# Score products for maxima over 32 rows, two heads in two row groups of TensorE's array

**Profiler page.** How to read it: one execution, slowest core, us unless ns; L and a number is a source line. 1 busy time by engine, 2 the same in 40 slices (tenths; PEclk the granted TensorE clock), 3 DMA queues, 4 the chain that set the end, 5 groups by cost and what they waited for, 6 DMA issues and landing times.

```text
span 682.7 us, 12214 instructions
## 1 busy us (share of the span) xinstructions
PE 604.9 (89%) x3764; PEld 324.1 (47%) x3764; DVE 480.3 (70%) x1083; ACT 433.3 (63%) x836; POOL 343.0 (50%) x477
## 2 busy tenths in 40 slices
PE   3559969988998999997799999979999999999886
PEld 1224333445653455433354674546555566555221
DVE  6799966865785789876655799656647856669822
ACT  3624646865695786865566666745857676766755
POOL 6288865876437534567370633742363432213450
PEclk9957996998899999999897999989999999999988
DMA  7173223436254434527181556353555455641110
GB/s 248 62 251 118 79 76 91 145 116 193 68 173 129 143 95 133 156 86 214 43 242 61 165 174 197 111 169 128 160 165 170 133 156 163 199 118 48 33 48 16
DMA packets 67231, 90.03 MB, mean 132 GB/s; under 512 B 6880, under 2 KB 54112, under 8 KB 66656
## 3 DMA queue, kind: packets, MB, share of 16 engines
q1 hardware_dynamic: 63072, 80.87, 38.4%
q0 software_dynamic: 4096, 8.40, 4.2%
HBM read 66.04 MB, written 22.81 MB: 130 GB/s over the span
## 4 chain that ended last, share of the span: by engine, by line
PE 46%; another core or an unknown queue 5%; DVE 4%; ACT 4%; issue 2%; SPq 1%; DMA 0%; POOL 0%; ACTq 0%; POOLq 0%; DVEq 0%
PE pv_ps L666 10%; PE slot L653 9%; PE slot L613 8%; PE slot L636 8%; PE slot L626 5%; ACT probsT L802 3%; DVE mx L1048 3%; PE slot L674 1%; PE slot L593 1%; PE slot L645 1%; PE slot L558 1%; SPq L489 0%; DMA parts_hbm<-parts 0%; SPq L490 0%
## 5 line engine op out<-in xcount | busy, mean ns | idle before, releaser
L1048 DVE TENSOR_REDUCE mx<-slot 128x1 f32<-128x512 f32 x512 | 323.4, 683 | 121.1 <-PE slot L636 71.1
L802 ACT ACTIVATE probsT<-slot 128x512 f32<-128x512 f32 x512 | 273.9, 604 | 95.8 <-PE slot L653 57.4
L636 PE MATMUL slot<-k_stack,q_stack 72*128 72x512 bf16 x512 | 170.4, 402 | 17.2 <-ACT probsT L802 5.8
L653 PE MATMUL slot<-q_stack,k_stack 75*128 75x512 bf16 x512 | 166.3, 393 | 18.4 <-DVE mx L1048 10.6
L666 PE MATMUL pv_ps<-probsT,v 128*32 128x512 f32 x1024 | 131.8, 635 | 0.0
L1165 POOL TENSOR_TENSOR hid<-th,up 128x512 f32<-128x512 f32 (+2 forms) x56 | 71.3, 1278 | 82.7 <-DVE th L911 76.0
L653 PEld LDWEIGHTS slot<-q_stack,k_stack 75*128 75x128 bf16 x512 | 48.5, 99 | 101.1 <-issue 42.2
L636 PEld LDWEIGHTS slot<-k_stack,q_stack 72*128 72x128 bf16 x512 | 49.7, 101 | 93.7 <-issue 42.2
L1172 POOL TENSOR_SCALAR mx_neg<-mx 128x16 f32<-128x16 f32 x32 | 8.9, 279 | 153.1 <-DVE mx L1048 125.3
L1153 POOL DMA_INDIRECT yg<-ys_hbm,index x64 | 62.0, 969 | 32.6 <-issue 16.8
L1142 POOL DMA_INDIRECT xs_hbm<-xn,index x64 | 63.0, 984 | 20.6 <-issue 17.7
(11 more groups left out here) (138 smaller groups left out, 602.7 us busy)
## 6 DMA issues: line engine op xcount, KB each, us to landing
wbuf<-in_experts SPq DMA_DIRECT2D x46, 544.0 KB, 4.9
q_stack<-parts_hbm SPq DMA_DIRECT2D x32, 288.0 KB
k_stack<-parts_hbm SPq DMA_DIRECT2D x96, 96.0 KB
wbuf<-in_experts SPq DMA_DIRECT2D x62, 128.0 KB, 2.1
parts_hbm<-parts SPq DMA_DIRECT2D x16, 384.0 KB
xg<-xs_hbm SPq DMA_DIRECT2D x24, 256.0 KB, 3.1
ys_hbm<-ys SPq DMA_DIRECT2D x24, 256.0 KB, 4.2
xs_hbm<-probsT SPq DMA_DIRECT2D x2, 2048.0 KB, 7.4
```

The costliest lines, as they stand in the source:

```text
L636: nc.tensor.matmul(ps[:, 0:N], q_stack[0:STACK, h, j * P:(j + 1) * P], k_stack[0:STACK, h, :], start=True, stop=True).then_inc(slot_full, 1)
L653: nc.tensor.matmul(ps[:, 0:N], k_stack[0:STACK + MAXROWS, h, j * P:(j + 1) * P], q_stack[:, h, :], start=True, stop=True).then_inc(slot_fu ...
L802: nc.scalar.activation(probsT[:, k % PROBS, a, :], ps[:, 0:N], ACT.Exp, scale=SCALE).then_inc(slot_free, 1)
L1048: nc.vector.tensor_reduce(mx[:, g, u // J, u % J:u % J + 1], ps[:, 0:N], AXIS.X, ALU.max)\
```

**Starting point.**

- measured, three runs: 681.13, 686.51, 686.6 us (median 686.51)
- profiled execution, its own time: 684.51 us
- span of the profile: 682.7 us
- mean granted clock of TensorE: 0.933 of full
- PE busy: 604.9 us (89%)
- PE weight loads busy: 324.1 us (47%)
- DVE busy: 480.3 us (70%)
- ACT busy: 433.3 us (63%)
- POOL busy: 343.0 us (50%)
- maxima on DVE (L1048), 512 of 683 ns: 323.4 us
- moved by DMA: 90.03 MB, 132 GB/s

**Computes.**

```python
def _L0_attn_ref(x, Wq, bq, Wk, bk, Wv, bv, Wo, bo, qn_w, kn_w):
    ...
    Q = _rmsnorm(Q, qn_w)
    K = _rmsnorm(K, kn_w)
    scores = jnp.einsum('bhqd,bhkd->bhqk', Q, K) / jnp.sqrt(jnp.float32(HD))
    attn = jax.nn.softmax(scores.astype(jnp.float32), axis=-1).astype(Q.dtype)
    out = jnp.einsum('bhqk,bhkd->bhqd', attn, V)
    ...
x = L0_attn_x
xn = _layernorm(x, axis=-1)
x = x + _L0_attn_ref(xn, ...) + _L0_ffn_ref(xn, ...)
xn = _layernorm(x, axis=-1)
x = x + _L1_attn_ref(xn, ...) + _L1_ffn_ref(xn, ...)
return x
```

**Patch.** The M products read 32 rows instead of 72: the upper and middle parts of Q against the upper and middle parts of K, four part products in place of nine. The first two heads of a group use rows 0 to 31 of the stacks, the last two rows 96 to 127, where the diff puts a second copy of those rows. The order of the 16 M stages of a group goes by pair_of, which alternates between a head of the first half and one of the second, so that two M stages in a row lie in different row groups. The rows of the stacks are reordered so that the 32 rows stand first. The E products still read 75 rows, with all nine part products. The stacks of a group are read in nine transfers instead of four: six in stage RF, for which M waits, and three in the new stage RG, for which E waits. The lists of all engines and the list of slots are new; their stages are the same but for RG.

```diff
@@ -78,6 +78,12 @@
     return ((r % 2) * NB[r // 2] + b) % WBUF[r // 2]
 
 
+def pair_of(u):
+
+    a, j = u // (2 * J) + HG // 2 * (u % 2), u // 2 % J
+    return a, j
+
+
 def norm_by(A):
 
     return "POOL" if A else "DVE"
@@ -87,78 +93,81 @@
          "SD", "SG", "SU", "UU", "VG", "XG", "XT"}
 ORDER = {
     "PE": """
-XT QV4 XT SG SU SG SU QK2 QV4 RK XT M8 QK M4 QK M8 QV M2 SD NT M6 QV XT QV2 M2 E M E6 M E M E5 PV E NT E M2 E SD
-M4 PV M4 E2 M2 E2 AT M E4 M2 E M3 PV E M2 E2 QK M QK M QV E M E M2 NT E QV M2 E QV M2 PV M4 AT E5 QV E M2 E M2
-E2 NT E M PV M E2 M2 E M E2 M E XG M4 E GU E4 XG PV E M E2 GU E RK NT E XG PV M E2 SG E3 SU GU M DN E2 XG M2 E2
...
+XT QV4 SG SU XT QK2 QV SG QV3 SU SD M4 RK M QK2 XT QV M3 QV M4 QV M4 QV SD M6 NT M8 XT M2 E3 M2 E3 M E2 M3 E4 M
+NT M2 E PV M E M2 E2 M4 PV M4 E3 M E5 M3 QK E4 PV E M2 NT QK AT M2 QV E3 M QV2 M2 PV M3 E3 QV M E2 M E3 M3 E2 NT
+E M E PV E4 M XG AT M2 XG PV M2 E3 GU E2 M E RK M E2 M GU E PV E2 XG E2 NT SG E2 SU M2 DN XG AT E GU M2 E M PV E
...
-ZERO PW RF3 ZERO RF WL4 NT WL PW WL2 NT WL RF WL4 NT WL3 RF WL XL2 NT WL XL WL2 XL WL NT PW XL RF XL WL XL YS2
-WL7 RF NT YS2 WL2 XL WL RF WL NT XL YS WL6 YS XL WL RF WL XL YS NT YS WL6 NT RF WL3 XL2 RF PW WL2 NT YS2 RF XL
...
+PW ZERO RF RG RF RG ZERO RF NT RG WL PW RF NT RG WL RF WL3 NT RG WL6 XL2 RF NT WL2 XL WL4 RG PW WL3 XL RF NT WL
+XL RG XL YS WL2 RF WL3 YS WL RG NT YS WL XL2 YS RF WL6 RG WL XL2 NT WL4 YS2 WL XL WL RF YS NT YS WL3 RG XL PW RF
...
@@ -191,7 +200,7 @@
         return [(kind, A, g, j, a) for A in seqs for g in range(G) for j in range(J) for a in range(HG)]
     if kind == "PV":
         return [(kind, A, g, p) for A in seqs for g in range(G) for p in range(PAIRS)]
-    if kind in ("RF", "MP", "NT", "PO", "AT"):
+    if kind in ("RF", "RG", "MP", "NT", "PO", "AT"):
         return [(kind, A, g) for A in seqs for g in range(G)]
     if kind == "OUT":
         return [(kind, s) for s in range(B)]
@@ -300,8 +309,8 @@
         rms = sb("rms", [P, J * 2, H])
         qk = sb("qk", [P, 2, N])
         parts = sb("parts", [P, 2, 3, N], BF16)
-        q_stack = sb("q_stack", [STACK + MAXROWS, H, N], BF16)
-        k_stack = sb("k_stack", [96, H, N], BF16)
+        q_stack = sb("q_stack", [P, H, N], BF16)
+        k_stack = sb("k_stack", [P, H, N], BF16)
         v = sb("v", [P, 2, J, VROW])
         mx = sb("mx", [P, G, HG, J])
         mx_neg = sb("mx_neg", [P, J, HG])
@@ -382,6 +391,7 @@
         parts_done = sem("parts_done")
         parts_out = [sem(f"{a}_parts_out") for a in "qk"]
         stack_in = [sem(f"stack_in{g}") for g in range(G)]
+        rest_in = [sem(f"rest_in{g}") for g in range(G)]
         v_done = sem("v_done")
         mxp_done = sem("mxp_done")
         mx_in = [sem(f"mx_in{g}") for g in range(G)]
@@ -460,20 +470,35 @@
                         sp.wait_ge(parts_done, 2 * A + a + 1)
                         sp.dma_start(hbm["parts"][A, a].rearrange("k p t -> p k t"), parts[:, a])\
                           .then_inc(parts_out[a], 16)
-                elif kind == "RF":
+                elif kind in ("RF", "RG"):
                     A, g = stage[1:]
-                    if A >= 1:
+                    if A >= 1 and kind == "RF":
                         sp.wait_ge(p_used, ((A - 1) * G + g + 1) * PAIRS)
-                    heads = slice(g * HG, (g + 1) * HG)
-                    q_rows = hbm["parts"][A, 0].rearrange("k (d h) t -> (k d) h t", h=H)[:, heads, :]
-                    k_rows = hbm["parts"][A, 1].rearrange("k (d h) t -> d k h t", h=H)[:, :, heads, :]
-                    sp.wait_ge(parts_out[0], 16 * (A + 1))
-                    sp.dma_start(q_stack[0:STACK, heads, :], q_rows.unsqueeze(1).broadcast_to([3 * HD, 3, HG, N]))\
-                      .then_inc(stack_in[g], 16)
-                    sp.wait_ge(parts_out[1], 16 * (A + 1))
-                    for b in range(3):
-                        sp.dma_start(k_stack[b * 3 * HD:(b + 1) * 3 * HD, heads, :], k_rows)\
+                    heads, upper = slice(g * HG, (g + 1) * HG), slice(g * HG + HG // 2, (g + 1) * HG)
+                    q_rows = hbm["parts"][A, 0].rearrange("k (d h) t -> (k d) h t", h=H)
+                    k_rows = hbm["parts"][A, 1].rearrange("k (d h) t -> k d h t", h=H)
+                    if kind == "RF":
+                        sp.wait_ge(parts_out[0], 16 * (A + 1))
+                        sp.dma_start(q_stack[0:48, heads, :], q_rows[0:16, heads].unsqueeze(0).broadcast_to([3, 16, HG, N]))\
                           .then_inc(stack_in[g], 16)
+                        sp.dma_start(q_stack[96:P, upper, :],
+                                     q_rows[0:16, upper].unsqueeze(0).broadcast_to([2, 16, HG // 2, N]))\
+                          .then_inc(stack_in[g], 16)
+                        sp.wait_ge(parts_out[1], 16 * (A + 1))
+                        for b in range(2):
+                            sp.dma_start(k_stack[b * 16:(b + 1) * 16, heads, :],
+                                         k_rows[b, :, heads].unsqueeze(0).broadcast_to([2, HD, HG, N]))\
+                              .then_inc(stack_in[g], 16)
+                            sp.dma_start(k_stack[96 + b * 16:96 + (b + 1) * 16, upper, :],
+                                         k_rows[b, :, upper].unsqueeze(0).broadcast_to([2, HD, HG // 2, N]))\
+                              .then_inc(stack_in[g], 16)
+                    else:
+                        sp.dma_start(k_stack[32:48, heads, :], k_rows[2, :, heads].unsqueeze(0).broadcast_to([2, HD, HG, N]))\
+                          .then_inc(rest_in[g], 16)
+                        sp.dma_start(q_stack[48:STACK, heads, :],
+                                     q_rows[16:24, heads].unsqueeze(0).broadcast_to([3, HD, HG, N])).then_inc(rest_in[g], 16)
+                        sp.dma_start(k_stack[48:STACK, heads, :], k_rows.rearrange("k d h t -> (k d) h t")[:, heads, :])\
+                          .then_inc(rest_in[g], 16)
                 elif kind == "NT":
                     A, g = stage[1:]
                     sp.wait_ge(*emptied(stage))
@@ -631,9 +656,11 @@
                 elif kind == "M":
                     A, g, u = stage[1:]
                     if u == 0:
-                        pe.wait_ge(stack_in[g], 64 * (A + 1))
-                    h, j = g * HG + u // J, u % J
-                    nc.tensor.matmul(ps[:, 0:N], q_stack[0:STACK, h, j * P:(j + 1) * P], k_stack[0:STACK, h, :],
+                        pe.wait_ge(stack_in[g], 96 * (A + 1))
+                    a, j = pair_of(u)
+                    h = g * HG + a
+                    rows = slice(96, P) if a >= HG // 2 else slice(0, 32)
+                    nc.tensor.matmul(ps[:, 0:N], q_stack[rows, h, j * P:(j + 1) * P], k_stack[rows, h, :],
                                      start=True, stop=True).then_inc(slot_full, 1)
                 elif kind == "NT":
                     A, g = stage[1:]
@@ -649,8 +676,10 @@
                     A, g, j, a = stage[1:]
                     if j == 0 and a == 0:
                         pe.wait_ge(mx_in[g], 16 * (A + 1))
+                        pe.wait_ge(rest_in[g], 48 * (A + 1))
                     h = g * HG + a
-                    nc.tensor.matmul(ps[:, 0:N], k_stack[0:STACK + MAXROWS, h, j * P:(j + 1) * P], q_stack[:, h, :],
+                    nc.tensor.matmul(ps[:, 0:N], k_stack[0:STACK + MAXROWS, h, j * P:(j + 1) * P],
+                                     q_stack[0:STACK + MAXROWS, h, :],
                                      start=True, stop=True).then_inc(slot_full, 1)
                 elif kind == "PV":
                     A, g, p = stage[1:]
@@ -1045,7 +1074,8 @@
                 elif kind == "M":
                     A, g, u = stage[1:]
                     ve.wait_ge(*filled(stage))
-                    nc.vector.tensor_reduce(mx[:, g, u // J, u % J:u % J + 1], ps[:, 0:N], AXIS.X, ALU.max)\
+                    a, j = pair_of(u)
+                    nc.vector.tensor_reduce(mx[:, g, a, j:j + 1], ps[:, 0:N], AXIS.X, ALU.max)\
                         .then_inc(slot_free, 1)
                 elif kind == "AT":
                     A, g = stage[1:]
```

More of the change, by code:

```diff
@@ L89 @@
     "PE": """
-XT QV4 XT SG SU SG SU QK2 QV4 RK XT M8 QK M4 QK M8 QV M2 SD NT M6 QV XT QV2 M2 E M E6 M E M E5 PV E NT E M2 E SD
-M4 PV M4 E2 M2 E2 AT M E4 M2 E M3 PV E M2 E2 QK M QK M QV E M E M2 NT E QV M2 E QV M2 PV M4 AT E5 QV E M2 E M2
-E2 NT E M PV M E2 M2 E M E2 M E XG M4 E GU E4 XG PV E M E2 GU E RK NT E XG PV M E2 SG E3 SU GU M DN E2 XG M2 E2
-PV M E4 M2 E M AT M3 GU XG E SG DN M2 AT PV E3 M OT M E2 M SU E QK GU M E M2 DN NT OY DN M2 PV M3 XG M E3 SD E M
-E M E M2 E DN M3 E GU E M E PV NT M E XG E M XG AT M E3 GU M2 DN E M3 GU M2 PV E2 QK M SD M3 XG E DN E M2 E3 GU
@@ L95 @@
[L95 to L109, removed]
@@ L110 @@
-M NT E M2 E2 M E2 M E AT2 E2 M E M2 E M3 E PV M E2 M E2 M4 E3 NT PV M E M E2 M2 E2 M E M2 E2 M E M2 E4 M E PV E4
-NT E2 PV E5 AT E2 PV E6 AT E2 PV E10 PV AT PV AT
```

(74 more changed lines are left out.)

**Effect.** New time over old: 1.0796, so slower.

The changed kernel takes 741.76 us (median of ten runs, 736.66 to 754.05) against 685.99 us before: a ratio of 1.0796 with a 95% interval of 1.0747 to 1.0845, some 55 us slower. The ratio is that of the undisturbed runs alone; the medians of all ten give 1.081. The forecast was 673 us.

What follows compares the result with a forecast made beforehand. The prediction took TensorE to bound the kernel more often than any other engine where the change acts. It summed 686.5 - 18 (overlap) + 4 (transfers) = 672.5 us and predicted 673 us, range 656 to 691.

Steps and rivals of the forecast that it cites:

- The transfers: Stack loads on SyncE's queue: nine transfers for four per group, 160 more at about 0.85 us, bytes up 22%; charged +4 us.
- room on SyncE's queue: The queue issuing the transfers waited 153.1 us for maxima alone, so some 136 us of added issues was taken to fit.
- the smaller first load: At the start, the maxima's products wait for 448 KB instead of 576; said to be worth a us.
- Fewer rows: Maxima's products on TensorE: the 512 streamed columns stay, so fewer rows got no gain of their own.
- The overlap: Neighbouring maxima's products in separate row groups on TensorE run side by side: at most 36 us less TensorE time, counted -18 us.
- a good half: Share of the 36 us counted as span saved, -18 us, since slot waits split pairs and some becomes idle time.
- The value products that I gave as a sign of overlap: Value products, 32 columns wide on TensorE: 16 took 1.92 us, 0.12 us each, read as array tiles working side by side.
- the row of three from which I took 0.22 us: Three products on TensorE, taken as ones for maxima, lasted 0.82 us: (0.82 - 0.38) / 2 = 0.22 us each.
- 165 pairs at 0.22 us: Disjoint pairs of neighbouring maxima's products in the new order, each saving 0.22 us: 36 us less TensorE time at most.
- The new lists: New order of stages: counted only for the pairs it holds, with no cost of its own in the sum.
- The way to slower that I named: Row groups overlap seldom or never, and 136 us of issues delay maxima and weights where TensorE is full: about 695 us.

**Why the prediction was wrong.**

The change was forecast at 673 us and took 742 us, 8.0% over before. The main cause is the stacks' new transfers, put at +4 us and measured at +41 us with 72-row products; the second is the narrow M products (those for the maxima, 32 rows), put at nothing and measured at +23 us. The steps, each a kernel built on the one above it:

| kernel | ratio to before | step |
|---|---|---|
| new lists of stages and slots alone | 1.014 | +10 us |
| and the new stacks, nine transfers and order of heads; M products of 72 rows, which wait for all nine | 1.074 | +41 us |
| and M products of 32 rows, all in one row group, which wait for six transfers | 1.108 | +23 us |
| and two row groups: the whole change | 1.080 | -19 us |

The second and the third step share one thing: the 72-row products wait for three transfers that the 32-row ones need not wait for. TensorE's waits for the stacks were 25.5 us with 72 rows and 13.9 us with 32, in the profiled runs. My estimate from these two is that up to 12 us belong to that wait, so that in the change itself the transfers cost 29 to 41 us and the fewer rows 23 to 35 us. The two ranges overlap, so that the transfers cost more than the rows is likely in the change itself, and shown only with the 72-row products. No run has the 32-row products in two row groups with the old transfers.

1. **The transfers, forecast +4 us, measured +41 us (29 at the least, by the estimate above).** This is the step that failed worst. I priced the nine transfers by their issue time and bytes and found room on SyncE's queue. The room was there (it still waited 144.9 us for maxima, before 153.1), but I did not look at the shape. Eight of the nine have a repeat of 2 or 3 as outermost dimension. Such transfers ran on few of the 16 DMA engines: from 40 to 48 us, in the first burst, the engines' share was 0.13 to 0.19 at 48 to 69 GB/s and two or three packets were in flight at nearly every moment. The old transfers had shares of 0.41 and 0.61 at 140 and 179 GB/s (32 to 40 us, before a 2 MB transfer joined them). With the same bytes and one transfer more, but 8 or 16 outermost, the share was 0.40 to 0.45, and the kernel fell from 742 to 716 us; with 72-row products it fell from 734 to 706 us. The Trainium skill states the rule on the page "DMA: Bandwidth & Descriptors", in the section on why a DMA increments its semaphore by 16: the number of engines is the largest one up to 16 that divides the outermost size of both sides. By it the eight would run on 2 or 3 engines, which is, as an estimate, a share of 0.13 or 0.19 for one at a time; the trace agrees (0.13 and 0.19).
   So of the 41 us, about 25 us are due to few engines (3.7 points, 1.074 to 1.037); in the changed kernel itself it was 20 us (2.9 points). What makes the rest, 1.037 against 1.014 or some 16 us, is open: 22% more bytes, six more transfers for each group, the wait of the 72-row products for all of them, the new order of the heads, or fewer rows outermost in the q stack's transfers (8 or 16, before 24). I also put the smaller first load, 448 KB in place of 576, at a us gained at the start; the first M product started 5 us later (46.1 us against 41.1).

2. **Fewer rows, forecast 0, measured +23 us** (the intervals of the two ratios make it 9 to 36, and 23 to 35 us is the estimate with the lifted wait). I gave the narrow product "no gain of its own" and never asked for a cost. TensorE takes 0.32 us from a 32-row product to a 75-row one or back, where 72 and 75 rows follow each other at 0.22 us. The order alternates often: 489 such changes, 49 us at full clock. Alone in the kernel before, with nothing else touched, 32 rows made it 46 us slower (ratio 1.068). That it is the change of shape and not the narrow product is seen where 32-row products of one row group follow each other: 0.22 us. The extra 0.10 us is one weight load that is no longer hidden. In the kernel before, the load of an E product started 0.22 us ahead of it, under the M product (401.15 and 401.37 us). In the changed kernel it started together with its own product (both at 403.63 us), and a load took 0.09 to 0.10 us. Why the load comes late at a change of height is open.

3. **The overlap, forecast -18 us, measured -19 us.** This step was right in its mechanism. That the size came out within a us is in part luck, as the two intervals leave 7 to 31 us and "a good half" of 36 us was a guess. Two products in separate row groups take 0.39 us together, as one does, and three take 0.60 us. The page "TensorE: Matmul & The Clock Gate" of the Trainium skill, in its part on packing small matmuls, has products in distinct row groups start within some 4 ns of each other; the trace agrees (128 of 140 runs of such products have their first two starts at most 0.01 us apart). The value products that I gave as a sign of overlap cost about (1.92 - 0.64) / 12 = 0.11 us each from start to start (16 take 1.92 us, four take 0.64 us), not the 0.12 us that I had from 1.92 / 16, and the row of three from which I took 0.22 us was one of E products, whose pace the M products of the kernel before share. Nothing hangs on either. But 165 pairs at 0.22 us cannot pay for 489 changes at 0.10 us: 36 against 49 us at full clock. Rows and overlap together came to +4 us with the transfers as changed and +10 us with those on more engines, so this half of the idea is at best even.

4. **The new lists, not in the sum, measured +10 us.** I took a new order as neutral. With the old transfers and 72-row products it is slower; with the new transfers it saves 62 us against the old order (ratio 1.171 to 1.080), which was made for four transfers for each group.

5. **The way to slower that I named** was half right. The time did go there through the transfers, but not by missing overlap, and for the greater part not by the time of the issues: a form with one issue more is faster.

The waits cost more than their own length. In the profiled runs the new lists with the new transfers at 72 rows hold 632.5 us of busy TensorE at a granted clock of 0.885, while the new lists with the old transfers hold 617.5 us at 0.915, for the same products. So of the 39 us between the two spans, 15 are more busy time for the same work, beside the lower clock, and 24 idle time. In the changed kernel TensorE's last product before the first burst ended at 31.9 us and the first M product began at 46.1 us. The granted clock was 0.50 of full, its lower level, in the windows from 36 to 88 us; in the kernel before it was so from 36 to 56 us.

**What to carry to other kernels.**

Read the outermost dimension of both sides of a transfer before its bytes: a repeat put outermost (2 or 3 copies) confined these transfers to two or three DMA engines (packets in flight from 40 to 48 us), and putting the rows outermost and the copies inside gave back 20 to 25 us with the same bytes. Before cutting a matmul down to 32 rows, count how often it alternates with full-height ones: each change cost 0.10 us here, and the overlap of two row groups gave 0.22 us for each pair. As a rule a run of narrow products has two such changes, so a run of two just about breaks even, and a gain wants longer runs. Price a change's transfers, its order and its products each by a run of its own: here the transfers (with 72-row products) were +15% with the old order and +6% with the new.
